# Attention with transposed probabilities: transposes moved from the tensor engine to DMA, value products in f16 halves

## The chip, the cores and the metric

One core of a Trainium2 chip. The metric is device microseconds for one launch of the whole program, median of three runs. The profile comes from one further execution.

## The reference, cut to what matters

A layer norm, an attention block with one key/value head shared by 16 query heads, and a residual, for 8 batches of 512 rows of 512 features. Keys and values are led by one null row; the bias comes from a small network over relative positions.

```python
xn = ln(x, g_norm)                                # (8, 512, 512)
q  = (xn @ Wq).reshape(b, n, 16, 64).transpose(0, 2, 1, 3)
k, v = split(xn @ Wkv)                            # 64 columns each, one head
k, v = [null_k; k], [null_v; v]
q, k = l2norm(q) * q_scale, l2norm(k) * k_scale
sim  = einsum('bhid,bjd->bhij', q, k) * 8.0 + bias # causal mask, null column always seen
attn = softmax(sim, axis=-1)
out  = einsum('bhij,bjd->bhid', attn, v)
y    = x + ln(out.reshape(b, n, 1024) @ Wout, g_out)
```

## The kernel before

Every engine has its own hand-written program; semaphores join them. The outer loop goes over the batches, the inner one over eight *pairs* of heads (`PAIRS`), and one turn of it is a *run*, `run(b, p)`. A run walks through the list `ORDER`, 20 steps, the same on each engine; the tables `FILL`, `DVE_STAGES`, `ACT_STAGES` and `POOL_STAGES` say at which step which other work (the next batch's projections, the output projection of the last batch) is put in. In `run(b, p)` the scores of pair `p + 1` are made while the probabilities of pair `p` are used.

For one pair:

- TensorE makes eight score tiles (`scores`, two heads by four blocks of 128 rows; causal, so 128 to 512 columns), each as two f16 products (L625, L626) into one of three banks `ps_s`.
- VectorE adds bias and mask and takes the row minimum of the negated scores (`add_bias`, L1196) into `pr`, f32, one slot per head, four slots.
- ScalarE takes the exponential in place and sums it (L838). GpSimd subtracts, adds and, once VectorE has inverted the denominator (`invert`, L1203), multiplies the f32 probabilities by it, four instructions a head (`normalise`, L951).
- TensorE transposes the 20 blocks of 128 by 128, f32, against the identity into two banks `ps_pt` (`turn_probs`, L635), five groups a pair. ScalarE drains three of the groups to `pts` (L861), VectorE two (L1239).
- TensorE multiplies with the values, f32, 64 columns of weights a head, both heads into one bank `ps_o` (`weigh_values`, L650). ScalarE takes the fp32r high half out (L848), VectorE the low half (L1242).

Once a batch there are: four turns of x (`xt`), 24 products for keys, values and null scores (`nul`, `kv`), eight query tiles of 12 fp32r products each (`project_q`, L571), and four output tiles of 25 products each (`project_out`, L667 and L672), all into two banks `ps_g`. The four output tiles stand in the three fills of run 0.

All DMAs are issued by SyncE (SP) on one queue, in program order: per run the bias rows (`load_bias`, L458) and the transposing DMA of the f16 query halves (`turn_q`, L467, SBUF to SBUF, 128 partitions by 1024 columns), per batch four loads of x, four of the residual and four stores of 256 KB each.

Of the kernel before, what the change touches and what calls it, by code (L numbers as in the profile page):

```python
# [39 lines left out]
GROUPS = 5  # L40
SBANKS = 3
PSLOTS = 4
# [3 lines left out]
S_ALL = sum(S_N)  # L46


GROUP = [[(0, 0, 0)], [(0, 1, 0), (0, 3, 384)], [(1, 0, 0)], [(1, 1, 0), (1, 3, 384)], [(0, 2, 0), (1, 2, 256)]]

PV_SETS = [[(0, ((0, 0), (2, 0)))], [(1, ((1, 0), (3, 0))), (3, ((1, 384), (3, 384)))], [(2, ((4, 0), (4, 256)))]]
PV_NEEDS = [2, 3, 4]
PV_FREES = {0: 0, 2: 0, 1: 1, 3: 1, 4: 2}
# [5 lines left out]
STEPS = len(ORDER)  # L59
TILE_OF = [(0, 3), (0, 2), (0, 1), (0, 0), (1, 3), (1, 2), (1, 1), (1, 0)]  # L60
# [3 lines left out]
    0: [[('c', 0, -1)], [('c', 1, -1)], [('c', 2, -1), ('c', 3, -1)]],  # L64
    1: [[('q1', 1, 0)], [('q1', 2, 0)], []],
    2: [[('q1', 3, 0)], [], [('xt', 0, 1)]],
    3: [[('xt', 1, 1)], [], [('xt', 2, 1), ('xt', 3, 1)]],
    4: [[('nul', 0, 1), ('kv', 0, 1), ('nn', 0, 1)], [('q0', 0, 1)], [('kvn', 0, 1)]],
    5: [[('q0', 1, 1)], [('q0', 2, 1)], []],
    6: [[('q0', 3, 1)], [], []],  # L70
    7: [[], [('pnt', 0, 0)], [('q1', 0, 1)]],
# [9 lines left out]
}  # L81
ACT_STAGES = {
# [3 lines left out]
}  # L86
POOL_STAGES = {
# [3 lines left out]
}  # L91

DN_AT, PN_AT, DEN_AT, RR_AT, NORM_AT = [5, 10], [5, 17], [5, 15], [9, 18], [9, 19]

QA_AT, QB_AT = 13, 14

PTS_AT = [3, 6, 10, 10, 14]
OH_AT, OL_AT = 19, 19
PT_BY_DVE = (1, 2)
# [14 lines left out]
def pair(b, p):  # L114

    if p >= PAIRS:
        b, p = b + 1, p - PAIRS
    return (b, p) if exists(b) else (None, None)
# [13 lines left out]
def stages(lags, b, p, step):  # L132

    for d in (-1, 0, 1):
        for k in range(3):
            for name, i, batch in fillers(b, p + d, k):
                for s, lag in enumerate(lags.get((name, i), lags.get(name, ()))):
                    if ORDER.index(("fill", k)) + lag + d * STEPS == step:
                        yield name, i, batch, s


def iterations(eng, run):

    def batch(b):
        for p in range(1, PAIRS):
            run(b, p)

    for p in range(1, PAIRS):  # L150
        run(-1, p)
    run(0, 0)
    batch(0)
    run(1, 0)
    with eng.Fori(1, B - 1) as b:
        batch(b)
        run(b + 1, 0)
    batch(B - 1)
    run(B, 0)
# [14 lines left out]
def general_uses():  # L174

    uses = {}
    for b in range(-1, B + 1):
        for p in range(PAIRS):
            for what, k in ORDER:
                if what == "fill":  # L180
                    for name, i, batch in fillers(b, p, k):
                        uses[batch, name, i] = len(uses)
                elif what == "qt" and pair(b, p + 2)[1] == 0:
                    uses[pair(b, p + 2)[0], "kt", 0] = len(uses)
    return uses
# [6 lines left out]
def g_use(b, name, i):  # L192

    if isinstance(b, int):
        k = G_USES[b, name, i]
        return k % 2, k // 2
    k = G_USES[2, name, i] - 2 * G_PER
    return k % 2, b * (G_PER // 2) + k // 2


def build(nc, x, cond, mask, g_norm, Wq, Wkv, q_scale, k_scale, null_bias,
# [8 lines left out]
    with ctx:  # L210
# [27 lines left out]
        nk_row = sb("nk_row", [P, DH])  # L238
        ks_row = sb("ks_row", [P, DH])
# [9 lines left out]
        nt = sb("nt", [H, RW])  # L249
# [4 lines left out]
        vst = sb("vst", [P, T, DH])  # L254
        v = sb("v", [P, T, DH])
        ka = sb("ka", [P, N], F16)
        kb = sb("kb", [P, N], F16)
        mask_u8 = sb("mask_u8", [P, N], U8)
# [3 lines left out]
        qss = sb("qss", [P, HC])  # L262
# [3 lines left out]
        qf = sb("qf", [P, HC, DH])  # L266
        ksq, kh = qsq[:, 0:T, :], qf[:, 0:T, :]
# [4 lines left out]
        qb = [sb(f"qb{i}", [DH + 1, 2, N], F16) for i in range(2)]  # L272
        tb = [sb(f"tb{i}", [P, 2, N]) for i in range(2)]
        pr = sb("pr", [P, HEADSLOTS, S_ALL])
# [25 lines left out]
        ez = pr[:, :, :].rearrange("p a b -> p (a b)")[:, T * D:2 * T * D].rearrange("p (t d) -> p t d", t=T)  # L300
# [4 lines left out]
        stage = [pts[:, 2 * i:2 * i + 2, :].rearrange("p a b -> p (a b)") for i in range(2)]  # L305
        prod = pr[:, :, :].rearrange("p a b -> p (a b)")[:, 2 * T * D:2 * T * D + H * DH]
# [20 lines left out]
        tab_out = [sem("tab_out0"), sem("tab_out1"), sem("tab_out_rest")]; rows_out = sem("rows_out")  # L327
# [15 lines left out]
        dn_ready = sem("dn_ready"); pn_ready = sem("pn_ready"); den_ready = sem("den_ready"); rr_ready = sem("rr_ready")  # L343
        normed = sem("normed"); pnat_ready = sem("pnat_ready"); pt_ps = sem("pt_ps"); pt_drained = [sem("pt_drained0"), sem("pt_drained1")]
# [3 lines left out]
        cmv_ready = sem("cmv_ready"); cve_made = sem("cve_made"); crs_ready = sem("crs_ready"); og_made = sem("og_made")  # L348
# [46 lines left out]
        def _(sp):  # L395
            def load_x(b, tiles):
                for t in tiles:
                    wait(sp, weights, 0 if is_first(b) else 1)
# [9 lines left out]
            for dst, src in ((nk_row[:], cond[0, :]), (s_row[:], q_scale), (ks_row[:], k_scale)):  # L408
# [30 lines left out]
            sp.dma_start(mask_u8[DH:DH + 1, :], mask[0:1, :]).then_inc(mask_in, 16)  # L439
# [3 lines left out]
            def store_table():  # L443
# [833 lines left out]
```

## Time and profile before

| | |
|---|---|
| median of 3 runs (lowest to highest) | 1214.9 us (1212.24 to 1215.8) |
| the profiled execution: its time, its span | 1218.93 us, 1217.1 us |
| busy share of the span: PE, PEld, DVE, ACT, POOL | 83%, 56%, 66%, 49%, 53% |
| chain that ended last: PE, POOL, issue, DVE, ACT, DMA | 48%, 15%, 14%, 13%, 6%, 3% |
| mean granted clock of TensorE | 0.923 |
| DMA queue of SP, share of the 16 engines | 27.3% |

PE is the matmul part of TensorE, PEld its weight loads, POOL is GpSimd. A matmul's modelled end lies behind the start of the next, so the price of one in a stream is read from start to start. The first scores of the eight batches start at 123.9, 241.5, 379.3, 517.8, 656.1, 794.5, 932.6 and 1070.8 us; the stretches below are cut there. A stretch's line has its ends, its length, the busy us of PE, PEld, DVE, ACT and POOL in that order with their instructions, TensorE's granted clock, the DMA share and what it moved.

### The profile page before, as it was taken

The page shows a single profiled execution, that of the slowest core. Times are in us where ns is not written, and L with a number is a line of the kernel's source. Part 1 is how long each engine was busy: PE and PEld are TensorE (multiplying, and loading weights), DVE is VectorE, ACT ScalarE, POOL GpSimd, SP SyncE. Part 2 cuts the span into 40 slices and gives each one's busy share as a digit, 9 for nine tenths or more (in the row PEclk, how much of TensorE's full clock was granted, in tenths as well). Part 3 has the DMA queues.
Part 4 walks back from the last instruction along what each step waited for, and adds up shares of the span by engine and source line. Part 5 has one row for each costly group of instructions (what it writes and reads, how often), then busy time and mean ns, then how long its engine had stood idle before and what let it go on. Part 6 is the DMA issues. An engine that isn't in the chain of part 4 may idle for free.

```text
span 1217.1 us, 21428 instructions
## 1 busy us (share of the span) xinstructions
PE 1012.2 (83%) x5472; PEld 680.7 (56%) x5472; DVE 797.9 (66%) x2118; ACT 599.2 (49%) x1657; POOL 645.5 (53%) x1255
## 2 busy tenths in 40 slices
PE   0654789899888979898788979898788979899788
PEld 0332356576466746576465756566465755567456
DVE  7544576866776476865866566866767566766763
ACT  4242555544556255643556255653556255553660
POOL 5222564745566364744656364754656364754760
PEclk9877888999799988999899988999898998999999
DMA  5108322223313141223313132132312232132311
GB/s 177 43 18 240 89 64 57 51 74 87 79 44 79 55 103 37 52 84 97 78 29 90 47 85 62 44 95 79 82 39 68 71 73 76 44 87 69 79 44 53
DMA packets 106545, 88.97 MB, mean 73 GB/s; under 512 B 72376, under 2 KB 72896, under 8 KB 106448
## 3 DMA queue, kind: packets, MB, share of 16 engines
q1 hardware_dynamic: 106448, 88.03, 27.3%
q14 instruction: 79, 0.65, 0.2%
q8 instruction: 18, 0.29, 0.1%
HBM read 62.80 MB, written 13.67 MB: 63 GB/s over the span
## 4 chain that ended last, share of the span: by engine, by line
PE 48%; POOL 15%; issue 14%; DVE 13%; ACT 6%; DMA 3%; DVEq 1%; ACTq 0%; POOLq 0%; SPq 0%
PE ps_g L672 12%; PE ps_o L650 11%; PE ps_g L571 10%; POOL pr L951 8%; PE ps_pt L635 5%; POOL rq L881 4%; PE ps_s L625 3%; DVE qss L1128 2%; PE ps_s L626 2%; PE ps_g L565 2%; DVE pr L1196 2%; ACT pr L838 2%; ACT qsq L805 2%; DVE pts L1239 1%; DMA xs<-x 1%
## 5 line engine op out<-in xcount | busy, mean ns | idle before, releaser
L838 ACT ACTIVATE pr<-pr,mn 128x512 f32<-128x512 f32 (+3 forms) x512 | 283.6, 555 | 281.8 <-DVE mn L1196 281.1
L951 POOL TENSOR_TENSOR pr<-pr,rr 128x128 f32<-128x128 f32 (+3 forms) x512 | 362.6, 739 | 0.0
L1196 DVE CUSTOM_DVE_ANT_0 pr<-ps_s,tb,nsn 128x512 f32<-128x512 f32 (+3 forms) x512 | 266.8, 546 | 108.8 <-PE ps_s L626 99.2
L635 PE MATMUL ps_pt<-ident,pr 128*128 128x128 f32 x1280 | 209.5, 291 | 88.2 <-DVE pts L1239 61.3
L635 PEld LDWEIGHTS ps_pt<-ident,pr 128*128 128x128 f32 x1280 | 156.2, 149 | 117.3 <-issue 76.2
L650 PE MATMUL ps_o<-pts,v 128*64 128x512 f32 (+3 forms) x1024 | 191.8, 518 | 0.0
L625 PE MATMUL ps_s<-ka,qa 128*128 128x512 f16 (+3 forms) x512 | 156.8, 306 | 27.0 <-DVE mn L1196 19.5
L881 POOL TENSOR_TENSOR rq<-qssg,half 128x8 f32<-128x8 f32 x64 | 105.4, 1647 | 127.8 <-DVE qssg L1131 127.8
L861 ACT ACTIVATE pts<-ps_pt 128x512 f32<-128x512 f32 x192 | 112.0, 583 | 123.3 <-PE ps_o L650 120.8
L626 PE MATMUL ps_s<-kb,qb 65*128 65x512 f16 (+3 forms) x512 | 154.9, 304 | 0.0
L650 PEld LDWEIGHTS ps_o<-pts,v 128*64 128x64 f32 x1024 | 73.4, 158 | 103.1 <-issue 98.0
L571 PE MATMUL ps_g<-wq_hi,xt_hi 128*128 128x512 f32 x256 | 110.2, 430 | 0.2 <-ACT xs L779 0.2
L625 PEld LDWEIGHTS ps_s<-ka,qa 128*128 128x128 f16 x512 | 50.0, 98 | 105.0 <-issue 45.6
L672 PE MATMUL ps_g<-wo_hi,ot_hi 128*128 128x512 f32 x256 | 101.2, 395 | 0.0
L672 PE MATMUL ps_g<-wo_lo,ot_hi 128*128 128x512 f32 x256 | 101.2, 395 | 0.0
L672 PE MATMUL ps_g<-wo_hi,ot_lo 128*128 128x512 f32 x256 | 101.2, 395 | 0.0
L941 POOL TENSOR_TENSOR den<-rs,pn 128x4 f32<-128x4 f32 x128 | 28.3, 221 | 137.2 <-ACT pn L855 136.8
L571 PE MATMUL ps_g<-wq_hi,xt_lo 128*128 128x512 f32 x256 | 100.7, 393 | 0.0
L571 PE MATMUL ps_g<-wq_lo,xt_hi 128*128 128x512 f32 x256 | 100.6, 393 | 0.0
L838 ACT ACTIVATION_READ_ACCUMULATOR pr<-pr,mn 128x1 f32 x512 | 96.0, 187 | 0.0
L1239 DVE COPY pts<-ps_pt 128x512 f32<-128x512 f32 x128 | 86.7, 677 | 2.6 <-PE ps_pt L635 2.5
L1128 DVE TENSOR_REDUCE qss<-qsq 128x8 f32<-128x512 f32 x64 | 43.8, 685 | 59.2 <-ACT qsq L805 58.4
(143 smaller groups left out, 1497.6 us busy)
## 6 DMA issues: line engine op xcount, KB each, us to landing
tb<-bias_table SPq DMA_DIRECT2D x64, 512.0 KB, 3.9
xs<-x SPq DMA_DIRECT2D x32, 256.0 KB, 3.8
res<-x SPq DMA_DIRECT2D x32, 256.0 KB, 3.4
out<-res SPq DMA_DIRECT2D x32, 256.0 KB, 2.0
bias_table<-bias_rows SPq DMA_DIRECT2D x8, 640.0 KB, 11.7
pts<-L_cond_Wq SPq DMA_DIRECT2D x4, 512.0 KB, 5.3
pts<-L_cond_Wout SPq DMA_DIRECT2D x4, 512.0 KB, 4.4
qn<-L_cond_w SPq DMA_DIRECT2D x1, 1024.0 KB, 10.4
```

The lines of the kernel that those rows point to most:

```text
L571: mm = pe.matmul(bank, lhs, rhs, start=i == 0, stop=i == len(pairs) - 1)
L625: pe.matmul(o, qa[p % 2][:, h, rows], ka[:, 0:S_N[t]], start=True, stop=False)
L626: pe.matmul(o, qb[p % 2][:, h, rows], kb[0:DH + 1, 0:S_N[t]], start=False, stop=True).then_inc(qk_ps, 1)
L635: mm = pe.transpose(ps_pt[n % 2][:, col + (t - kb_) * P:col + (t - kb_ + 1) * P], pr[:, slot(p, h), at_:at_ + P], ident[:])
L650: mm = pe.matmul(ps_o[h * DH:(h + 1) * DH, kb_ * P:N], v[:, kb_, :], pts[:, (GROUPS * p + g) % PSLOTS, col:col + w], start=kb_ == 0, stop= ...
L672: mm = pe.matmul(bank[:], o[:, q, rows], w[:, q, :], start=False, stop=q == PAIRS - 1 and o is ot_lo)
L838: act.activation(e, e, ACT.Exp, bias=mn[:, s, t:t + 1], scale=-1.0, accum_out=rs[:, s, t:t + 1]).then_inc(exp_done, 1)
L861: act.activation(pts[:, n % PSLOTS, :], ps_pt[n % 2][:], ACT.Copy).then_inc(pt_drained[n % 2], 1)
L881: pool.tensor_tensor(dst, src, half[:, 0:width], ALU.pow).then_inc(ready, 1)
L951: m = pool.tensor_tensor(e, e, rr[:, s, t:t + 1].broadcast_to([P, S_N[t]]), ALU.mult)
L1196: dve.tensor_tensor_reduce(pr[:, s, S_AT[t]:S_AT[t] + S_N[t]], ps_s[i % SBANKS][:, 0:S_N[t]], tb[p % 2][:, h, off:off + S_N[t]], 1.0, nsn[ ...
L1239: dve.tensor_copy(pts[:, n % PSLOTS, :], ps_pt[n % 2][:]).then_inc(pt_drained[n % 2], 1)
```

## The change: what it does

- The exponentials are no longer multiplied by the inverted denominator. ScalarE copies a head's whole 128 by 1280 exponentials to f16 (`high_half`), GpSimd subtracts that copy for a second f16 half (`low_half`), side by side in `hl[h]`. SP turns `hl[h]` with one transposing DMA a head (`turn_probs`, now SP's): 2560 columns for head 1, 2688 for head 0. `hl` has one buffer a head; `pt0`, `pt1`, where the turned blocks land, have two.
- `normalise`, the transposes on TensorE, the drains of their banks and both `ps_pt` banks are gone. `pr` has one slot a head instead of two.
- The values are scaled per column to f16 halves too. `weigh_values` makes three f16 products (high by high, low by high, high by low), 36 instructions a pair, one run later than before (pair `p - 1` in run `p`), into one of two banks `ps_ob`.
- The inverted denominators, as two f16 parts, ride in the last 128 columns of the next pair's `hl[0]`; `spread_norms` (`rn`) lays them out with eight small products, ScalarE scales and copies them to `rb`, VectorE multiplies the value products by `rb` (`scale_out`), and the high and low halves are made from that.
- The general banks `ps_g` are three; each projection is dealt out in two halves (`c` and `c+`, ...), the output tiles over runs 0 to 2, all of the next batch's query tiles over runs 3 to 7. `ORDER` has 15 steps. ScalarE now also copies the raw queries out of PSUM.

```diff
-ORDER = [('qk', 0), ('qk', 1), ('fill', 0), ('qk', 2), ('pt', 0), ('qk', 3), ('pt', 1), ('qk', 4),
-         ('fill', 1), ('qk', 5), ('pt', 2), ('qk', 6), ('pt', 3), ('qk', 7), ('qt', 0), ('fill', 2),
-         ('pt', 4), ('pv', 0), ('pv', 1), ('pv', 2)]
+PV_RUNS = [[(0, 1, 2, 0), (3, 3, 2, 2)], [(2, 2, 2, 1), (7, 1, 1, 3)], [(5, 3, 2, 2)], [(9, 1, 1, 3)]]
+ORDER = [('qk', 0), ('qk', 1), ('fill', 0), ('qk', 2), ('qk', 3), ('pv', 0), ('fill', 1), ('pv', 1),
+         ('fill', 2), ('qk', 4), ('qk', 5), ('pv', 2), ('qk', 6), ('fill', 3), ('qk', 7)]
 FILL = {
-    0: [[('c', 0, -1)], [('c', 1, -1)], [('c', 2, -1), ('c', 3, -1)]],
...
+    0: [[('rn', 6, -1)], [], [('rn', 7, -1)], [('c', 0, -1), ('c', 1, -1)]],
+    1: [[('c+', 0, -1)], [('xt', 0, 1)], [('xt', 1, 1), ('c+', 1, -1)], [('c', 2, -1), ('c+', 2, -1)]],
+    2: [[('xt', 2, 1), ('c', 3, -1)], [('c+', 3, -1)], [('xt', 3, 1)], [('rn', 0, 0)]],
...
+HI_AT = [7, 17]
+LO_AT = [5, 15]
...
+        hl = [hl_all[:, 2 * S_ALL:4 * S_ALL + P], hl_all[:, 0:2 * S_ALL]]
+        pt0 = sb("pt0", [P, 2, 2 * BLOCKS + 1, P], F16)
+        pt1 = sb("pt1", [P, 2, 2 * BLOCKS, P], F16)
...
+            def turn_probs(b, p, h):                                   # SP
+                wait(sp, pv_done, at(b, PAIRS, p - 1))
+                if not h:
+                    wait(sp, rn_ps, at(b, PAIRS, p - 2))
+                sp.wait_ge(pl_made, at(b, H, 2 * p + h + 1))
+                if not h:
+                    wait(sp, parts_made, at(b, PAIRS, p))
+                sp.dma_start(turned_to(p, h), hl[h], transpose=True).then_inc(pt_in[h][p % 2], 16)
...
+            def weigh_values(b, p, s):                                 # PE
+                bank, (half_p, half_v) = ps_ob[p % OBANKS], ((0, 0), (1, 0), (0, 1))[s]
+                for kb_, runs in enumerate(PV_RUNS):
+                    for i, (first, step, n, q) in enumerate(runs):
+                        for h in range(2):
+                            blocks = turned_to(p, h)[:, BLOCKS * half_p + first:...:step, :]
+                            mm = pe.matmul(bank[h * DH:(h + 1) * DH, q * P:(q + n) * P], v[:, half_v, kb_, :], blocks, ...)
...
+            def high_half(b, p, h):                                    # ACT
+                act.wait_ge(exp_done, at(b, 64, 8 * p + T * (h + 1)))
+                turned(act, *prior(b, p), h)
+                act.activation(hl[h][:, 0:S_ALL], pr[:, h, :], ACT.Copy).then_inc(ph_made, 1)
...
+            def low_half(b, p, h):                                     # POOL
+                pool.wait_ge(ph_made, at(b, H, 2 * p + h + 1))
+                pool.tensor_tensor(hl[h][:, S_ALL:2 * S_ALL], pr[:, h, :], hl[h][:, 0:S_ALL], ALU.subtract).then_inc(pl_made, 1)
...
+            def scale_out(b, p):                                       # DVE
+                dve.wait_ge(pv_done, at(b, PAIRS, p + 1))
+                drained(dve, b, "rn", p)
+                dve.tensor_tensor(rb[:], ps_ob[p % OBANKS][:], rb[:], ALU.mult).then_inc(on_made, 1)
```

## Rows read from the trace of the kernel before

**Rows 1.** Stretches by batch: window, length, busy of five engines, clock, DMA share, GB/s.

```profile
0.00:123.90 123.90, 56.19 (x190) 31.86 (x191) 67.24 (x122) 42.03 (x61) 36.17 (x52) 0.84 0.41 122
...
517.80:656.10 138.30, 121.03 (x674) 82.31 (x674) 94.05 (x255) 70.36 (x202) 77.74 (x154) 0.94 0.26 69
...
1070.80:1217.10 146.30, 126.22 (x708) 87.38 (x708) 85.70 (x231) 65.72 (x193) 70.39 (x146) 0.97 0.25 66
```

**Rows 2.** The chain that ended last, shares of the span by engine.

```profile
PE 48%; POOL 15%; issue 14%; DVE 13%; ACT 6%; DMA 3%; DVEq 1%; ACTq 0%; POOLq 0%; SPq 0%
```

**Rows 3.** Groups by line, batch 3 alone: count | busy us, mean ns | idle before.

```profile
L951 POOL TENSOR_TENSOR pr<-pr,rr 128x128 f32<-128x128 f32 (+1 forms) x64 | 45.4, 740 | 0.0
...
L635 PE MATMUL ps_pt<-ident,pr 128*128 128x128 f32 x160 | 25.6, 286 | 11.4 <-DVE pts L1239 8.3 <-ACT pts L861 3.1
L650 PE MATMUL ps_o<-pts,v 128*64 128x512 f32 (+3 forms) x128 | 24.1, 521 | 0.0
...
L861 ACT ACTIVATE pts<-ps_pt 128x512 f32<-128x512 f32 x24 | 14.0, 582 | 15.6 <-PE ps_o L650 15.6
...
L1239 DVE COPY pts<-ps_pt 128x512 f32<-128x512 f32 x16 | 10.8, 677 | 0.0
...
L1242 DVE TENSOR_TENSOR ot_lo<-ps_o,ot_hi 128x512 fp32r<-128x512 f32 x8 | 5.5, 688 | 3.2 <-ACT ot_hi L848 3.2
...
L1203 DVE RECIPROCAL rr<-den 128x4 f32<-128x4 f32 x16 | 2.8, 174 | 3.0 <-POOL den L941 2.9
```

**Rows 4.** TensorE's matmuls in order of time: start us, us, line, tiles, shape.

```profile
606.95 0.39 PE L625 MATMUL ps_s<-ka,qa 128*128 128x512 f16 x1
607.18 0.38 PE L626 MATMUL ps_s<-kb,qb 65*128 65x512 f16 x1
...
627.99 0.28 PE L625 MATMUL ps_s<-ka,qa 128*128 128x256 f16 x1
628.11 0.28 PE L626 MATMUL ps_s<-kb,qb 65*128 65x256 f16 x1
628.22 0.60 PE L635 MATMUL ps_pt<-ident,pr 128*128 128x128 f32 x4
```

**Rows 5.** The queries' transposing DMA: issue ns and time to landing, lowest, median, highest.

```profile
L467 SPq DMA_TRANSPOSE qa<-qn x64: 1232/1241/3447, 111.8 to 1158.7; - x64
...
DMA to landing us min/median/max: 3.0/4.4/7.8
```

**Rows 6.** Stretches: one transposing DMA; one load of bias rows; before the clock fell.

```profile
309.85:311.35 1.50, 1.50 (x8) 1.12 (x8) 0.54 (x4) 0.99 (x4) 1.50 (x3) 0.50 0.91 175
...
637.80:641.00 3.20, 3.20 (x11) 1.07 (x12) 1.82 (x3) 1.45 (x5) 3.12 (x6) 0.50 0.49 164
...
303.00:308.60 5.60, 2.66 (x16) 1.26 (x14) 5.16 (x14) 3.58 (x12) 3.31 (x8) 1.00 0.02 6
```

**Rows 7.** Groups by shape, whole span: the nearest rows for the two half-making instructions.

```profile
L951 POOL TENSOR_TENSOR pr<-pr,rr 128x512 f32<-128x512 f32 x128 | 137.3, 1073 | 0.0
...
L951 POOL TENSOR_TENSOR pr<-pr,rr 128x128 f32<-128x128 f32 x128 | 51.1, 399 | 0.0
...
L899 POOL TENSOR_TENSOR pr<-pts,nk_row 128x1024 f32<-128x1024 f32 x4 | 12.5, 3117 | 11.0 <-DVE res L1013 10.6 <-DVE nk_row L993 0.4
...
L740 ACT ACTIVATE wo_hi<-pts 128x1024 fp32r<-128x1024 f32 x4 | 4.1, 1044 | 9.3 <-DMA pts<-L_cond_Wout 9.3
```

**Rows 8.** The chain in order of time, its end: start us, us, what.

```profile
1188.21 0.44 PE ps_g L667
1188.65 5.60 PE ps_g L672 x24
...
1211.79 0.71 DVE cbn L1152
```

More of the change, by code:

```diff
@@ L72 @@
+EVICTS = {
+    0: [(6, -1, 6), (7, -1, 11)],
+    1: [],
+    2: [],
+    3: [(0, 0, 0), (1, 0, 6)],
+    4: [(2, 0, 3)],
+    5: [(3, 0, 8)],
+    6: [(4, 0, 6)],
+    7: [(5, 0, 11)],
 }
 DVE_STAGES = {
[5 rows of a table removed]
+    'kv+': [-3],
+    'kvn': [2, 6],
+    'nn': [3],
+    'pnt': [2],
+    'xt': [-7, -3, 5],
+    'c+': [3, 5],
+    'q0+': [2, 7, 10],
+    'q1+': [2, 6, 8],
+    ('c+', 1): [-1, 5],
+    ('xt', 1): [-7, -5, 3],
+    ('q0+', 0): [2, 7, 11],
+    ('q0+', 1): [3, 7, 8],
+    ('c+', 3): [2, 4],
@@ L97 @@
-PTS_AT = [3, 6, 10, 10, 14]
-OH_AT, OL_AT = 19, 19
-PT_BY_DVE = (1, 2)
+    'kvn': [2],
+    'xt': [-11],
+    'c+': [-1],
+    'q0+': [-2, 6],
+    'q1+': [1, 4],
+    ('q0+', 0): [3, 8],
+    ('q1+', 0): [1, 21],
+    ('q1+', 1): [1, 8],
+    ('q0+', 2): [0, 7],
+    ('c+', 1): [0],
+    ('xt', 1): [-9],
+    ('q0+', 1): [-2, 8],
+    ('c+', 2): [0],
+}
+DN_AT = [12]
+PN_AT = [14]
+DEN_AT = [14]
+RR_AT = [20]
+PNAT_AT = [18]
+HI_AT = [7, 17]
+LO_AT = [5, 15]
+KT_AT = 14
+QB_AT = 10
+OL_LAG = 1
@@ L132, in stages, with due @@
 def stages(lags, b, p, step):
-    for d in (-1, 0, 1):
-        for k in range(3):
+    for d in (-2, -1, 0, 1):
+        for k in range(FILLS):
             for name, i, batch in fillers(b, p + d, k):
                 for s, lag in enumerate(lags.get((name, i), lags.get(name, ()))):
-                    if ORDER.index(("fill", k)) + lag + d * STEPS == step:
-                        yield name, i, batch, s
+                    when = ORDER.index(("fill", k)) + lag + d * STEPS
+                    if is_lead_in(b) and p == 0 and d == 0:
+                        when = max(when, 0)
+                    if when == step:
+                        yield name.rstrip('+'), i, batch, s
+def due(steps, b, p, step):
+    for h, s in enumerate(steps):
+        if s % STEPS == step:
+            b_, p_ = pair(b, p + 1 - s // STEPS)
+            if b_ is not None:
+                yield (b_, p_, h) if len(steps) > 1 else (b_, p_)
 def iterations(eng, run):
     def batch(b):
-        for p in range(1, PAIRS):
+        for p in range(PAIRS):
             run(b, p)
-    for p in range(1, PAIRS):
-        run(-1, p)
-    run(0, 0)
+    batch(-1)
     batch(0)
-    run(1, 0)
     with eng.Fori(1, B - 1) as b:
         batch(b)
-        run(b + 1, 0)
     batch(B - 1)
-    run(B, 0)
+    for p in range(T + 1):
+        run(B, p)
 def at(b, per, n):
@@ L181, in general_uses @@
                     for name, i, batch in fillers(b, p, k):
-                        uses[batch, name, i] = len(uses)
-                elif what == "qt" and pair(b, p + 2)[1] == 0:
-                    uses[pair(b, p + 2)[0], "kt", 0] = len(uses)
+                        if not name.endswith("+"):
+                            uses[batch, name, i] = len(uses)
     return uses
@@ L380, in drained, with rows_turned @@
             eng.wait_ge(g_drained[bank], before + 1)
+        def rows_turned(eng, b):
+            last = {}
+            for t in sorted(range(T), key=lambda t: G_USES[2, "xt", t]):
+                last[G_USES[2, "xt", t] % GBANKS] = t
+            for t in last.values():
+                drained(eng, b, "xt", t)
         def claim(eng, b, name, i):
@@ new lines, in weigh_values, with spread_norms @@
+                if s == 2:
+                    mm.then_inc(pv_done, 1)
+            def spread_norms(b, p):
+                bank = claim(pe, b, "rn", p)
+                turned(pe, *following(b, p), 0)
+                for t in range(T):
+                    for h in range(2):
+                        mm = pe.matmul(bank[h * DH:(h + 1) * DH, t * P:(t + 1) * P], pick[:, h * T + t:h * T + t + 1].broadcast_to([4 * T, DH]),
+                                       pt0[0:4 * T, (p + 1) % 2, 2 * BLOCKS, :], start=True, stop=True)
+                mm.then_inc(rn_ps, 1)
@@ L707, in run @@
                 for what, i in ORDER:
-                    if what == "qt" and pair(b, p + 2)[0] is not None:
-                        if pair(b, p + 2)[1] == 0:
-                            turn_k(pair(b, p + 2)[0])
-                    elif what == "qk" and fb is not None:
+                    if what == "qk" and fb is not None:
                         scores(fb, fp, i)
@@ L715, in run @@
                             fill(*f)
-                    elif what == "pt" and exists(b):
-                        turn_probs(b, p, i)
-                    elif what == "pv" and exists(b):
-                        weigh_values(b, p, i)
+                    elif what == "pv" and pair(b, p - 1)[0] is not None:
+                        weigh_values(*pair(b, p - 1), i)
             iterations(pe, run)
@@ L954, in run @@
             def run(b, p):
-                fb, fp = pair(b, p + 1)
                 if is_lead_in(b) and p == 4:
```

599 lines of the change are left out of this document (354 added, 245 removed), and 16 rows, old and new, of tables (ACT_STAGES, DVE_STAGES, FILL, POOL_STAGES).

## The prediction

> **What bounds the kernel now.** I read the stretches by batch first, because the totals mix the lead-in with the loop: after 123.9 us without scores, a batch takes 138.3 us [rows 1]. In it TensorE is busy 121.0 us, VectorE 94.1, GpSimd 77.7, ScalarE 70.4, and the DMA engines 0.26 of the time, 36 us. The chain that ended last says the same: 48% PE, and no other engine over 15% [rows 2]. The groups of one batch then show what the change touches [rows 3]: 160 f32 transposes, 25.6 us busy with 11.4 us of idle time before them, nearly all waits for VectorE's and ScalarE's drains, and 128 records of the f32 value products, 24.1 us. The reader is to see that these 49.7 us lie on the bounding engine, and that the drains (14.0 us of ScalarE, 10.8 of VectorE) stand between one and the other. The DMA engines are three quarters idle.
>
> **The change part by part, in one batch (eight runs).**
>
> *TensorE.* Out: 25.6 + 24.1 = 49.7 us, leaving 71.3. In: per pair three products over the 20 blocks. In a stream a 256-column f16 matmul starts 0.11 to 0.12 us after the one before, a 512-column one 0.23 [rows 4], so a 128-column one is put at 0.056. One product is four slots of 256 and two of 128 columns: 4 x 0.11 + 2 x 0.056 = 0.55 us, three are 1.66, if the two heads, 64 weight columns each, run side by side. They do in the f32 products: 128 records of 521 ns mean are 66.7 us of durations in 24.1 us busy, where the modelled ends alone would not hide so much [rows 3]. That is 13.3 us a batch; one after the other it is 26.5. The eight norm products a pair, 128 columns, add 0.22 (at most 0.45) a pair, 1.8 (3.6). New sum 71.3 + 15.1 = 86.4 us (at most 101.4). It is 34.6 us less, and the 11.4 us of drain waits go as well.
>
> *VectorE.* Out 10.8 (drains) and half of the inversions, 1.4; in `scale_out`, a 512-column instruction like the low half at 0.688, 5.5; two more small ones a pair at 0.174, 2.8; for values, scales and mask about 0.5 net. 94.1 becomes 90.7, 11.3 a run. *ScalarE.* Out 14.0. In: 16 high halves of 1280 columns. The nearest row is the 1024-column copy at 1044 ns [rows 7], so 1.30 us, 20.8; and 16 copies of 512 columns (raw queries, norms) at 0.582, 9.3. 70.4 becomes 86.5, 10.8 a run. *GpSimd.* Out 45.4. In: 16 low halves. With one full operand it takes 1073 ns for 512 columns and 399 for 128, 1.755 ns a column, so 2.42 us for 1280; with two full operands 3117 for 1024, so 3.90 [rows 7]. The low half has two, and I take 3.90. 77.7 becomes 94.7 at most, 11.8 a run.
>
> *DMA.* This is the resource that the change loads. One 256 KB transposing DMA of 1024 columns moved at 175 GB/s with a share of 0.91 over 1.50 us: 1.37 us of all 16 engines. A 512 KB load of bias rows took 0.49 of 3.20, 1.57 us [rows 6]. A pair's new DMAs are 20 and 21 blocks of 128 columns: 41/8 x 1.37 = 7.0 us. With the queries' 1.4, the bias's 1.6 and twelve 256 KB transfers a batch at 0.8 each, 1.2 a run, the engines are busy 11.2 us a run, where they were 4.5.
>
> The Trainium skill (Advanced Engine Details and Errata, section X-Bar Transpose (TRN2)) says that transposing DMAs are as fast as regular ones, at 350 to 400 GB/s. Here the transposing DMA moved 256 KB in 1.37 us, 191 GB/s, where the regular load's 512 KB in 1.57 are 334; the trace does not bear the rule out at this size, and a run by it has its own place below.
>
> *The ring around `hl[h]`.* It has one buffer a head, so a run can't be shorter than: landing of the old halves, high half, low half, issue. Landing is not shown for 2560 columns. The 1024-column one lands after 3.0 us at best and 4.4 in the median [rows 5], of which 1.4 is data; 2.5 times the data is 3.5. So 1.6 + 3.5 = 5.1 at the low end; 3.0 + 3.5 = 6.5 with the median, which I take as the nearest; and 8.4 if the issue instruction, 1.24 us for 8 blocks [rows 5], grows with the blocks to 3.1 before any data moves. Ring: 6.5 + 1.3 + 3.9 = 11.7 us, from 5.1 + 1.3 + 2.4 = 8.8 to 8.4 + 1.3 + 4.0 = 13.7. On top comes queueing. SP is one queue in program order: behind a half that waits for its low half stand the other head's half, the stores and the next run's bias and queries. A half that finds the engines in another transfer waits for the rest of it: 3.5 squared over twice a run of 13.4 is 0.5, the same for the others together 0.2, for SP's own issue of 3.1 us 0.4. ScalarE's high half stands behind an exponential, GpSimd's low half behind a root: 0.6. Together 1.7.
>
> *An ordinary run:* ring 11.7 + 1.7 = **13.4 us**. TensorE's (86.4 - 17)/7 = 9.9, VectorE's 11.3, ScalarE's 10.8, GpSimd's 11.8 and the DMA engines' 11.2 lie beside it. If the ring were shorter, VectorE and GpSimd would be late next, at 11.3 to 11.8.
>
> *Run 1* holds 51 of the 100 output products. 24 of them took 5.60 us [rows 8], 0.233 each: 11.9; with two turns of x 1.3, scores 2.2 and values 1.7, 17.1 us at full clock, and at the loop's granted 0.94 [rows 1] 18.1. TensorE bounds this run, 4.7 above the ordinary.
>
> *Ends.* Lead-in: 123.9 as now, plus 5 for three query tiles (36 products, 8.4 us) that move ahead of the first batch; TensorE was busy only 56 of those 123.9 us [rows 1], so it may be 0 to 8. Tail after the last scores: exponential 0.6, high 1.3, low 3.9, landing 6.5, values 1.7, scaling and halves 2.6, the 100 output products 23.2 in a row as now, and from the end of the last to the end of the span 5.3 as now (1188.2 to 1211.8, then to 1217.1) [rows 1, 8]: 45.1.
>
> *Sum:* 123.9 + 5 + 64 runs x 13.4 + 7 x 4.7 (run 1 of the first batch has no output tiles) + 45.1 = 1064.5 us of span, against 1217.1. In general 206.9 + 64 x run. The profiled execution took 1218.93, 1.8 above its span and 4.0 above the median of 1214.9, so the median forecast is 1064.5 - 2.2 = **1062 us**.
>
> **The rivals.**
>
> 1. *The halves move at the regular rate.* 655 KB at the bias rows' price is 2.0 us instead of 3.5; the ring is 11.7 - 1.5 + 1.7 = 11.9, next to GpSimd's 11.8. 206.9 + 64 x 11.9 - 2.2 = 966 us. For it: the DMA rows at hand are short and may hold a start-up. Against it: the share was 0.91 while it ran, so the engines were busy, not starting. The Trainium skill's rule just named would give this case.
> 2. *All upper ends of the ring.* 13.7 + 1.7 = 15.4 a run: 1190 us. For it: the issue instruction's 1.24 us; landings reached 7.8 [rows 5] in a queue a quarter full.
> 3. *Slower: the halves queue behind each other.* The engines are at 11.2 us of a 13.4 us run. If each landing waits out the other head's 3.5 us and the bias rows' 1.6, instead of the 1.7, a run is 11.7 + 5.1 = 16.8: 1280 us. It decides from a run of (1217.1 - 206.9)/64 = 15.8 us. For it: one queue, program order, transposes issued back to back when SP falls behind. Against: the two heads' rings are half a run apart by their place in `ORDER`.
> 4. *TensorE's clock.* It is granted 0.94 now. It fell to 0.50, the 1.2 GHz level, after 5.6 us in which TensorE was busy 2.7, and stayed there through 1.5 us in which it was at work all the time [rows 1, 6]. With idle time between bursts of every ordinary run it may sit at the low level more. At 0.65 the 9.9 us become 9.9 x 0.94/0.65 = 14.3, and with a part of the waits a run is 14.8: 1152 us. Against: its busy share falls only from 121.0/138.3 = 0.87 to 86.4/112 = 0.77.
> 5. *The value products don't run side by side.* TensorE needs 13 us more a batch, all of it under the ring but in run 1 (1.7 x 7): 1074 us. It moves nothing and stays inside the forecast.
>
> **How the numbers follow.** Forecast (runs of 12.4 to 14.4 us, 998 to 1126 us) 0.55; rival 1 0.15; rival 2 0.10; rival 3 0.10; rival 4 0.07; the rest, of unknown size, 0.03. The range of 8 in 10 takes the forecast, rival 4, most of rival 1 and half of rival 2: 955 to 1190. What a measurement of this kernel can tell from no change is 0.3%, 3.6 us. Faster by more: all but rival 3, a corner of rival 2 and part of the rest, 0.87; within 0.02; slower 0.11.
>
> **What would show it.** Right: transposes and drains gone, value products near 1.7 us a pair; an ordinary run of 13 to 14 us and run 1 near 18 between first scores; DMA share near 0.8 in the loop; ScalarE's high halves waiting for a landing, or GpSimd busy at 3.9 us a low half. Landings of about 6.5 us confirm the ring; 5 or less with a share near 0.6 rival 1; over 9 rival 3. A granted clock under 0.8 is rival 4. The forecast is wrong if VectorE or TensorE, not the ring, ends the waits of ordinary runs.

## The result: slower, by 4.4%

| | before | after |
|---|---|---|
| median of 4 runs (lowest to highest) | 1213.57 us (1208.76 to 1215.8) | 1270.84 us (1256.37 to 1272.72) |
| ratio, 95% interval | | 1.0441 (1.0401 to 1.0481) |
| the profiled execution: its time, its span | 1218.93, 1217.1 us | 1271.63, 1269.8 us |
| mean granted clock of TensorE | 0.923 | 0.843 |
| VectorE busy | 797.9 us | 955.5 us |
| DMA queue of SP, share of the 16 engines | 27.3% | 57.0% |

The forecast was 1062 us, with a range of 955 to 1190 and a chance of 0.87 that the kernel gets faster. The measured time lies above all of the range. Rival 3 gave nearly this time, 1280 us, but it is not what happened: the halves land after 5.8 us at most, where its sign was over 9.

The first scores of the batches of after start at 126.6, 251.5, 391.9, 538.2, 682.0, 828.2, 971.9 and 1114.4 us. The stretch of batch 3 answers to [rows 1]; the columns are the same, busy us of PE, PEld, DVE, ACT and POOL, then clock, DMA share and GB/s.

```profile
538.20:682.00 143.80, 112.50 (x738) 75.07 (x739) 113.97 (x260) 85.12 (x203) 72.09 (x81) 0.87 0.59 141
```

A batch takes 143.8 us for 138.3 [rows 1]. TensorE has 8.5 us less to do in it, and VectorE, from which the change was to take 3 us, has 20 us more. No engine is full: TensorE is busy 78%, VectorE 79%. The groups of batch 3 by line, count | busy us, mean ns | idle before, say where VectorE's time went; they answer to [rows 3].

```profile
L1123 POOL TENSOR_TENSOR hl<-pr,hl 128x1280 f16<-128x1280 f32 x16 | 42.9, 2679 | 26.2 <-ACT hl L1035 26.2
...
L778 PE MATMUL ps_s<-ka,qa 128*128 128x512 f16 (+1 forms) x65 | 22.2, 346 | 32.4 <-DVE mn L1400 22.5 <-ACT kb L1025 9.8
...
L1035 ACT ACTIVATE hl<-pr 128x1280 f16<-128x1280 f32 x16 | 20.2, 1261 | 0.1
...
L1451 DVE COPY qb<-qa 64x1024 f16<-64x1024 f16 x8 | 13.0, 1621 | 0.0
...
L1419 DVE TENSOR_SCALAR hl<-rr 128x8 f16<-128x8 f32 x8 | 8.5, 1064 | 1.1
```

Three things are to be seen. The copy of the query rows takes 1621 ns; in the trace of before the same copy had a median of 546. An instruction on 8 columns takes 1064 ns in the mean, where its shortest in this trace takes 171. And TensorE sits idle 22.5 us of the batch ahead of its scores until VectorE has taken the row minimum (L1400) and so freed a bank. Over the whole span these waits are 178.1 us (what waited, for what, us in all, times, longest):

```profile
PE ps_s L778 <- DVE mn L1400: 178.1, 102, 4.7
```

The prediction named this as its own sign of being wrong: VectorE, not the ring, ends the waits. ScalarE's high halves, on the other hand, waited 0.1 us for anything: the ring that the forecast rests on does not bind.

The order of time shows one such place. Columns: start us, us, engine, line, tiles, shape, and idle time with what ended it.

```profile
568.03 2.61 POOL L1123 TENSOR_TENSOR hl<-pr,hl 128x1280 f16<-128x1280 f32 x1 [2.40 <-ACT hl L1035]
...
568.46 0.22 PE L779 MATMUL ps_s<-kb,qb 65*128 65x128 f16 x1
568.64 2.28 DVE L1451 COPY qb<-qa 64x1024 f16<-64x1024 f16 x1
...
570.85 0.67 DVE L1407 TENSOR_TENSOR rb<-ps_o,rb 128x512 f32<-128x512 f32 x1
571.45 0.46 DVE L1400 CUSTOM_DVE_ANT_0 pr<-ps_s,tb,nsn 128x256 f32<-128x256 f32 x1
...
571.98 0.61 PE L778 MATMUL ps_s<-ka,qa 128*128 128x512 f16 x1 [3.29 <-DVE mn L1400]
```

GpSimd's low half runs from 568.03 to 570.64. VectorE's copy starts at 568.64 and ends 0.28 us after the low half, at 570.92. The scaling of the outputs (L1407) and the eviction of a score tile (L1400) stand behind the copy, and TensorE waits 3.29 us until the tile is out; 1.87 of these are the copy's 2.28 us beyond the 0.41 that it takes undisturbed. This is no single case: of the 64 copies of the trace 46 started inside a low half, and each of them ended 0.27 to 0.28 us after it; the other 18 took 410 to 418 ns. What follows is also slower, by the stretches before and behind the wait:

```profile
563.00:568.40 5.40, 5.40 (x25) 4.13 (x23) 5.08 (x8) 3.52 (x8) 2.92 (x5) 1.00 0.47 108
571.98:577.70 5.72, 5.49 (x14) 3.56 (x15) 4.11 (x13) 3.57 (x11) 1.77 (x6) 0.50 1.03 230
```

The granted clock is 1.00 (the 2.4 GHz level) in 5.4 us of unbroken work, and 0.50 (1.2 GHz) in the 5.7 us behind the idle 3.3 us.

### The profile page after: what moved, and what is told of

Its sections match the earlier page's. It is cut to its first block and busy times, and to the rows that moved or that the text cites. A ratio compares the mean times of both kernels' runs of the same rounds, so it can differ in the third digit from the quotient of the medians.

```text
span 1269.8 us, 21995 instructions
## 1 busy us (share of the span) xinstructions
PE 952.2 (75%) x5984; PEld 626.1 (49%) x5984; DVE 955.5 (75%) x2161; ACT 717.2 (56%) x1665; POOL 602.3 (47%) x679
## 5 line engine op out<-in xcount | busy, mean ns | idle before, releaser
L1123 POOL TENSOR_TENSOR hl<-pr,hl 128x1280 f16<-128x1280 f32 x128 | 341.5, 2668 | 205.1 <-ACT hl L1035 204.8
L1400 DVE CUSTOM_DVE_ANT_0 pr<-ps_s,tb,nsn 128x512 f32<-128x512 f32 (+3 forms) x512 | 267.5, 546 | 128.5 <-PE ps_s L779 100.5
L778 PE MATMUL ps_s<-ka,qa 128*128 128x512 f16 (+3 forms) x512 | 178.4, 353 | 218.2 <-DVE mn L1400 178.1
L795 PE MATMUL ps_o<-pt,v 128*64 128x256 f16 (+1 forms) x2304 | 173.2, 305 | 4.8 <-issue 4.8
L1035 ACT ACTIVATE hl<-pr 128x1280 f16<-128x1280 f32 x128 | 161.4, 1261 | 1.4 <-DMA pt<-hl 0.7
L795 PEld LDWEIGHTS ps_o<-pt,v 128*64 128x64 f16 x2304 | 125.1, 131 | 56.2 <-issue 45.0
L716 PE MATMUL ps_g<-wq_hi,xt_hi 128*128 128x512 f32 x256 | 114.0, 446 | 0.0
L1451 DVE COPY qb<-qa 64x1024 f16<-64x1024 f16 x64 | 98.9, 1545 | 0.0
L1016 ACT ACTIVATE ot_hi<-rb 128x512 fp32r<-128x512 f32 x64 | 40.2, 629 | 80.8 <-DVE rb L1407 80.8
L1419 DVE TENSOR_SCALAR hl<-rr 128x8 f16<-128x8 f32 x64 | 67.2, 1050 | 12.5 <-DMA pt<-hl 3.7
L1335 DVE TENSOR_TENSOR qf<-qf,rq 128x512 f32<-128x512 f32 x64 | 61.0, 953 | 8.0 <-POOL rq L1055 8.0
L1411 DVE TENSOR_TENSOR ot_lo<-rb,ot_hi 128x512 fp32r<-128x512 f32 x64 | 51.6, 806 | 18.2 <-ACT ot_hi L1016 16.6
```

The source lines that it names most:

```text
L716: mm = pe.matmul(bank, *pairs[i], start=i == 0, stop=i == 2 * n - 1)
L778: pe.matmul(o, qa[p % 2][:, h, rows], ka[:, 0:S_N[t]], start=True, stop=False)
L795: mm = pe.matmul(bank[h * DH:(h + 1) * DH, q * P:(q + n) * P], v[:, half_v, kb_, :], blocks, start=s == 0 and kb_ == 0 and i == 0, stop=s ...
L1035: act.activation(hl[h][:, 0:S_ALL], pr[:, h, :], ACT.Copy).then_inc(ph_made, 1)
L1123: pool.tensor_tensor(hl[h][:, S_ALL:2 * S_ALL], pr[:, h, :], hl[h][:, 0:S_ALL], ALU.subtract).then_inc(pl_made, 1)
L1400: dve.tensor_tensor_reduce(pr[:, h, S_AT[t]:S_AT[t] + S_N[t]], ps_s[i % SBANKS][:, 0:S_N[t]], tb[p % 2][:, h, off:off + S_N[t]], 1.0, nsn[ ...
```

## The experiments

**The theory.** An instruction of VectorE that meets GpSimd's 2.6 us low half is held until that has ended, if it is of certain kinds; VectorE works in program order, so the scores behind it are evicted late, TensorE waits for a bank, and its clock falls. The rivals, by their numbers in the expectations: 1, the ring of landing, high half and low half, and so the length of the way from high half to low half; 2, the order of the steps, with the work dealt out in halves; in one run 3, the DMA traffic. They are not the rivals of the prediction. Each run is set against runs of before on the same chip, and the ratios of the runs are compared.

**low_in_four.**

```diff
-                pool.tensor_tensor(hl[h][:, S_ALL:2 * S_ALL], pr[:, h, :], hl[h][:, 0:S_ALL], ALU.subtract).then_inc(pl_made, 1)
+                w = S_ALL // 4
+                for k in range(4):
+                    a = pool.tensor_tensor(hl[h][:, S_ALL + k * w:S_ALL + (k + 1) * w], pr[:, h, k * w:(k + 1) * w],
+                                           hl[h][:, k * w:(k + 1) * w], ALU.subtract)
+                a.then_inc(pl_made, 1)
```

> The 1280-column low half on GpSimd goes as four instructions of 320 columns in a row; nothing else changes. Theory (VectorE's stretched instructions stand still for the whole of GpSimd's one 2.63 us instruction): the longest stretched copy and parts instruction falls from 2.3 to 2.6 us to about 0.2 to 0.6 us plus 0.66 us, VectorE's busy time from 955 us to 830 to 880 us, and the time from 1271 us to 1120 to 1200 us. Rival 1 (the ring of landing, high half, low half): the ring does not get shorter, so 1265 to 1300 us. Rival 2 (the work dealt out in halves, PE's order, sets the run): VectorE's busy time falls and the time stays above 1240 us. If GpSimd holds VectorE off for any work, in one piece or four, VectorE's busy time stays at 930 to 955 us and so does the time.

Measured: 1171.8 us, 0.9663 of before (0.963 to 0.9696); VectorE busy 836.1 us, its copy 600 ns in the mean and 985 at most. A piece took GpSimd 893 ns in the mean where a quarter of the whole is 0.66 us. Lowest, median and highest tell two causes apart:

```profile
L1125 POOL TENSOR_TENSOR hl<-pr,hl x512: 781/796/1639, 131.6 to 1126.5; 128x320 f16<-128x320 f32 x171
```

The shortest piece takes 781 ns already, so about 0.12 us is the price of a piece; the rest of the mean comes from the longer ones, 28% of the pieces, each of which began while an instruction of VectorE was running (the copy in 54 of 143), so that GpSimd is also held by VectorE. The times are the theory's; the ring got longer and the kernel faster by a thirteenth of the time, so the ring was not the bound.

**low_a_tenth.** The same line with `w = S_ALL if is_first(b) and p == 0 else 128` columns.

> The low half on GpSimd covers 128 of its 1280 columns from the second pair on (the other columns keep the first pair's low half; the transposing DMA and the products still work on all of them). Theory (stretched VectorE): VectorE's busy time falls from 955 us to 770 to 810 us, and the time to 1060 to 1150 us. Rival 1 (the ring): some 2.3 us less for each half, 64 runs, so about 1271 - 64 x 2.3 = 1124 us with VectorE's busy time wherever it may be. Rival 2 (order and halves): above 1220 us. Rival 3 (DMA traffic beside the loads): 1250 to 1275 us, as the traffic is the same.

Measured: 1080.2 us, 0.8901 (0.8871 to 0.8931); VectorE busy 758.4 us. The traffic is the same, at a DMA share of 67.7%, so the DMA rival is out. But the time lies within 44 us of the ring's 1124, and this run alone does not part theory from ring. The run leaves out nine tenths of the low half.

**parts_elsewhere, qb_by_scalar.** The two instructions that are stretched most, L1419 with L1421 and L1451, go to other engines:

```diff
-                dve.tensor_scalar(rr_parts[:, 0], rr[...], RSCALE, None, ALU.mult).then_inc(rhi_made, 1)
...
-                dve.scalar_tensor_tensor(rr_parts[:, 1], rr[...], RSCALE, rr_parts[:, 0], ALU.mult, ALU.subtract
...
+                act.activation(rrs[:], rr[...], ACT.Copy, scale=RSCALE)
+                act.activation(rr_parts[:, 0], rr[...], ACT.Copy, scale=RSCALE).then_inc(rhi_made, 1)
...
+                pool.tensor_tensor(rr_parts[:, 1], rrs[:], rr_parts[:, 0], ALU.subtract).then_inc(parts_made, 1)
```

```diff
-                        dve.tensor_copy(qb[qp % 2][0:DH], qa[qp % 2][0:DH]).then_inc(qb_ready, 1)
...
+                        act.activation(qb[qp % 2][0:DH], qa[qp % 2][0:DH], ACT.Copy).then_inc(qb_ready, 1)
```

> The two 8-column halves of the reciprocals (together 96 us of VectorE's busy time) are made by ScalarE (two copies) and GpSimd (one subtraction) in place of VectorE. Theory (stretched VectorE): VectorE's busy time falls by 60 to 100 us, to 855 to 895 us, and the time by 30 to 80 us, to 1190 to 1240 us, unless the next VectorE instruction in the line meets the same low half and waits in its place: then VectorE's busy time falls by under 40 us. Rival 1 (the ring): within 10 us of 1271, or more, as ScalarE's two small copies stand before the high half. Rival 2 (order): above 1255 us.

> The copy of the query rows (64 partitions x 1024, f16; 99 us of VectorE's busy time, 41 us before the change) is made by ScalarE at the same step. Theory (stretched VectorE): VectorE's busy time falls by 70 to 100 us to 855 to 885 us, ScalarE's rises by 64 x 1.04 = 67 us, and the time falls by 30 to 80 us to 1190 to 1240 us. Rival 1 (the ring, of which ScalarE's high half is a part): 1271 us or up to 64 x 1.04 = 67 us more. Rival 2 (order): above 1255 us.

Measured: 1238.0 us, 1.0188 (1.0141 to 1.0235), VectorE busy 867.9; and 1239.3 us, 1.0208 (1.0169 to 1.0247), VectorE busy 882.7. Both as the theory had it, near its upper ends: in the first the copy still took 1145 ns in the mean, and the transposing DMAs took 5.0 us to land instead of 4.2 (see four_and_parts); in the second TensorE waited 80.0 us for the copy, now behind ScalarE's exponentials. (L1419 and L1421 are busy 103.4 us in after, 67.2 + 36.2, and not the 96 of the expectation.)

**low_in_eight, low_by_scalar.** Eight pieces of 160 columns; and, for the low half, a second copy like the high half by ScalarE, which leaves out the subtraction.

> The low half as eight GpSimd instructions of 160 columns. Four took 893 ns each, 3.57 us in all, against 2.67 us for one. Theory (VectorE stands still for as long as one GpSimd instruction lasts): VectorE's busy time falls on from 836 us (four pieces) to 790 to 820 us, while a whole low half grows to 4.0 to 5.0 us; the time goes to 1130 to 1175 us, by VectorE, as the ring of 4.2 + 1.3 + 4.5 = 10.0 us is still under the 18 us of a run. Rival 1 (the ring sets the run): above 1185 us, as each half takes some 0.7 us longer. Rival 2 (order): 1165 to 1180 us, no change.

> ScalarE writes the low half's place by a second copy of the exponentials (the subtraction is left out, so what lies there is no low half); GpSimd has none of it. All other traffic and products stay. Theory: VectorE's busy time is that of the tenth of a low half, 755 to 775 us, ScalarE's grows by 128 x 1.26 = 161 us to 875 us, and the time is 1070 to 1130 us. Rival 1 (the ring, 4.2 + 1.3 + 1.3 us, against 4.2 + 1.3 + 2.7 us after and 4.2 + 1.3 + 0.5 us with a tenth): half way between a tenth's 1080 us and 1271 us, so about 1135 to 1200 us. Rival 2 (ScalarE becomes the bound as its copies stand in line before the exponentials): above 1150 us with VectorE's busy time under 775 us.

Measured: 1201.3 us, 0.990 (0.9856 to 0.9944), VectorE busy 805.2, a low half 8 x 549 = 4.39 us; and 1148.5 us, 0.9455 (0.9409 to 0.9502), VectorE busy 752.7. The theory's times are missed in both, and both lie in the ranges of rival 1. VectorE's busy time fell about as the theory said, but with eight pieces VectorE waited 50.5 us for low halves, and with ScalarE's second copy the exponentials stood behind it. So the length of the way from high half to low half may count as well, once it grows.

**four_and_moved, eight_and_moved.** The edits of low_in_four (or eight), parts_elsewhere and qb_by_scalar together.

> Three edits together: the low half in four pieces, the copy of the query rows by ScalarE, the reciprocals' halves by ScalarE and GpSimd. Theory: VectorE's busy time falls from 836 us by 38 + 62 us less what moves on to the next instruction in line, to 735 to 775 us; the time from 1172 us to 1110 to 1150 us. Rival 1 (the ring, lengthened by ScalarE's copies): 1172 us or more. Rival 2 (order): 1160 to 1180 us.

> The same three edits with eight pieces. Theory: VectorE's busy time 720 to 760 us, the time 1095 to 1145 us. Rival 1 (the ring): 10 to 50 us above the same with four pieces. Rival 2 (order): as the same with four pieces within 5 us.

Measured: 1203.2 us, 0.9917 (0.9889 to 0.9945), and 1223.9 us, 1.0097 (1.0065 to 1.0129), with VectorE busy 755.4 and 733.7 us. The theory is wrong in both, and rival 1 is right: there is little work left on VectorE, and they are slower than four pieces alone. TensorE waited 53.5 and 74.0 us for ScalarE's copy, and the transposing DMAs took 5.0 us to land where they took 4.2 before.

**tenth_and_delay.** This one parts the hold from the length. Ahead of the tenth, GpSimd raises 12 columns to a power, into a tile that nothing reads:

```diff
+                wait(pool, junk_made, at(b, H, 2 * p + h))
+                pool.tensor_tensor(junk[:, 0:12], ones[:, 0:12], half[:, 0:12], ALU.pow).then_inc(junk_made, 1)
```

> As the run with a tenth of the low half (1080 us), and ahead of each tenth GpSimd raises 12 columns to a power, of which 8 take 1.65 us, so that high half to low half is again as long as with the whole low half (2.2 + 0.5 us), but on 12 columns. Theory (VectorE stands still while GpSimd works through long columns in SBUF, and is not held by the power, beside which its instructions kept their 413, 172 and 690 ns): VectorE's busy time stays at 755 to 790 us and the time at 1080 to 1115 us. Rival 1 (the length of the ring is what cost 191 us): 1200 to 1275 us at a busy time of VectorE under 790 us. If the power holds VectorE off as well: busy time above 850 us and the time above 1150 us. Half and half: near 1175 us.

Measured: 1100.8 us, 0.907 (0.9035 to 0.9105), VectorE busy 761.1. The groups of that run, GpSimd's two and VectorE's copy and parts:

```profile
L1128 POOL TENSOR_TENSOR junk<-ones,half 128x12 f32<-128x12 f32 x128 | 293.3, 2292 | 129.0 <-ACT hl L1037 128.2
...
L1129 POOL TENSOR_TENSOR hl<-pr,hl 128x128 f16<-128x128 f32 (+1 forms) x128 | 64.2, 502 | 0.0
```

```profile
L1457 DVE COPY qb<-qa 64x1024 f16<-64x1024 f16 x64 | 28.8, 450 | 0.9 <-DMA qa<-qn 0.9
...
L1425 DVE TENSOR_SCALAR hl<-rr 128x8 f16<-128x8 f32 x64 | 12.0, 188 | 17.3 <-DMA pt<-hl 8.9
L1427 DVE SCALAR_TENSOR_TENSOR hl<-rr,hl 128x8 f16<-128x8 f32 x64 | 11.3, 176 | 9.9 <-DVE hl L1425 8.6
```

GpSimd needs 2.29 + 0.50 = 2.79 us between the high half and the issue of the DMA, more than the 2.67 of after, and is busy 614.8 us, as in after (602.3). Only VectorE goes free: 450, 188 and 176 ns for 1545, 1050 and 566. That is worth (1.0441 - 0.907) x 1212 = 166 us, 1212 being a run of before. TensorE's waits for the row minimum fall from 178.1 us to 85.6:

```profile
PE ps_s L780 <- DVE mn L1406: 85.6, 95, 5.5
```

Its busy time falls as well: the same 5984 matmuls take 900.9 us at a granted clock of 0.884, where they took 952.2 at 0.843. The length that is then left costs (0.907 - 0.8901) x 1212 = 20 us.

**moved_from_under.** `RR_AT` from 20 to 21, `QB_AT` from 10 to 6, `PNAT_AT` from 18 to 25.

> No work is added, removed or shortened: VectorE's copy of the query rows goes from step 10 to step 6 and its reciprocals' halves from step 5 to step 6, ahead of where head 0's low half runs (11 to 14 us after a run's first eviction), and GpSimd's null product behind the low half. Theory (it is who meets the low half that counts): of VectorE's 955 us 40 to 110 us go, and as many or half as many from the time: 1160 to 1240 us. Rival 1 (the ring): 1265 to 1290 us, as the halves are later, not earlier. Rival 2 (order): any time from 1250 to 1290 us, with no tie to VectorE's busy time.

Measured: 1281.6 us, 1.0587 (1.0521 to 1.0653), VectorE busy 908.8. The theory's time is missed, and the measured one lies in the ranges of both rivals: 47 us left VectorE's busy time, but the copy now stood ahead of its data, and other instructions met the low half in its place (the output's low half 1087 ns in the mean, for 806).

```profile
L1451 DVE COPY qb<-qa 64x1024 f16<-64x1024 f16 x64 | 50.8, 793 | 47.4 <-DMA qa<-qn 47.3
```

The 47.4 us of idle time ahead of it are a new wait that this run added, so it does not decide between theory and rivals.

**four_and_parts.** As parts_elsewhere with four pieces, but with the new 32-byte tile `rrs` allocated behind all others and not ahead of `hl` and `pt`.

> The low half in four pieces, and the reciprocals' halves by ScalarE and GpSimd; the 32 bytes that this needs stand behind all other tiles, where they stood ahead of the halves in the runs in which a transposing DMA took 5.0 us in place of 4.2 us. Theory: VectorE's busy time falls from 836 us to 770 to 800 us and the time from 1172 us to 1130 to 1160 us; the landing is back at 4.2 us. If the tiles' place has nothing to do with the landing, it stays at 5.0 us. Rival 1 (the ring, with two small copies more ahead of the high half): 1175 us or more. Rival 2 (order): 1165 to 1180 us.

Measured: 1177.4 us, 0.9702 (0.9666 to 0.9737), VectorE busy 792.2, landing 4.2 us. The landing's part of the expectation holds. The theory's time does not come, and the measured one lies in the ranges of both rivals: ScalarE's two copies made the scaling on VectorE wait 17.1 us for ScalarE.

**tenth_and_long_delay, four_and_reciprocals.** The delay with 16 columns; and four pieces, with the parts made without ScalarE:

```diff
+                pool.tensor_tensor(dens[:], den[:, s:s + 2, :], down[:], ALU.mult).then_inc(dens_made, 1)
...
+                dve.reciprocal(rrs[:], dens[:])
...
+                    dve.reciprocal(rr_parts[:, 0], dens[:]).then_inc(rhi_made, 1)
...
+                pool.tensor_tensor(rr_parts[:, 1], rrs[:], rr_parts[:, 0], ALU.subtract).then_inc(parts_made, 1)
```

> As tenth_and_delay (1101 us), with 16 columns raised to a power ahead of each tenth: about 2.9 + 0.5 us, near the 3.57 us that four pieces of 893 ns take, with VectorE left alone. If what is left between four pieces (1172 us, VectorE busy 836 us) and a tenth (1080 us, 758 us) is the pieces' hold on VectorE, the time is 1100 to 1125 us. If it is the longer stretch from high half to low half, 1150 us or more. By the slope so far, 21 us for 2.2 us more a half, 3.4 us would cost some 27 to 30 us: 1107 to 1112 us.

> The low half in four pieces; VectorE makes the first halves of the reciprocals by two more reciprocals of the scaled-down denominators (in no run did a reciprocal of VectorE take over 203 ns beside a low half), GpSimd scales the denominators and subtracts for the second halves. Theory: VectorE's busy time falls from 836 us by 62 us, less 2 x 64 x 0.2 = 25 us for the reciprocals, to 795 to 810 us, and the time, without ScalarE's two copies that stood in its line, from 1172 us to 1135 to 1165 us. If GpSimd's two small instructions more and the added waits cost as much as they free: 1165 to 1185 us.

Measured: 1131.2 us, 0.9327 (0.9299 to 0.9356), VectorE busy 757.0, with 2.95 + 0.50 = 3.45 us a half; and 1162.8 us, 0.9579 (0.955 to 0.9608), VectorE busy 795.8. The first lies 6 us above the theory's upper end: the length costs more than its slope from 2.8 us on. Of the 92 us between four pieces and a tenth, (0.9327 - 0.8901) x 1212 = 52 are length, and 41 are left for the hold and for the 0.12 us by which the four pieces (3.57 us) are longer still. The second is as expected, and the fastest kernel of the study that does all of the work: 4.2% under before and 8% under after.

## Why the prediction was wrong, step by step

*The step that failed* is "An ordinary run: ring 11.7 + 1.7 = 13.4 us ... VectorE's 11.3 ... lie beside it". VectorE's 11.3 us were put together from durations that held beside GpSimd's normalising instructions of before, 1073 ns and shorter [rows 7]. The change replaced them by single instructions of 2.63 us, and a VectorE instruction of the wrong kind that meets one lasts until it has ended. In batch 3 VectorE was busy 114.0 us, 14.2 a run, and did not lie beside the rest: TensorE stood waiting for it. What GpSimd does to VectorE was in no term and no rival, though the trace of before showed it: there the copy's lowest, median and highest durations were these.

```profile
L1233 DVE COPY qb<-qa x64: 410/546/1106, 118.9 to 1168.3; 64x1024 f16<-64x1024 f16 x64
```

A copy of fixed size that takes 410 to 1106 ns is held by something, and the trace says by what: 17 of these copies took 410 to 420 ns, and each of the other 47 ended 0.28 us behind one of GpSimd's multiplications (L951). In after (lowest, median and highest again):

```profile
L1451 DVE COPY qb<-qa x64: 410/1816/2326, 121.5 to 1215.2; 64x1024 f16<-64x1024 f16 x64
```

The Trainium skill states this. "SBUF — State Buffer", section "SBUF: two separate sides", says that VectorE and GpSimd share one pair of ports to SBUF, and that an instruction of VectorE in a mode that uses two ports, or with two inputs in SBUF while that of GpSimd reads SBUF too, and one of GpSimd shut each other out for a whole instruction. The trace of after agrees, with the 46 copies that ended 0.27 to 0.28 us behind a low half. The stretched instructions here are copies and scalings from SBUF, of which no trace shows the mode, and operations with two inputs in SBUF; the eviction of the scores, with one input in PSUM, kept a mean of 544 to 547 ns in every run. The rule speaks against a long GpSimd instruction, and it should have been a rival.

*The ring.* Too long in all its parts: landing 4.2 us for 6.5 (the issue 2.63, not 3.1), the low half 2.63 for 3.90 (the nearest row was the one-operand rate, 2.42), the high half 1.26 for 1.30; 8.1 us for 11.7. It bounds nothing in after.

*TensorE.* "leaving 71.3" is wrong as well. The 25.6 and 24.1 us of [rows 3] are busy times of groups that overlap: with the groups not shown they add up to some 183 us where TensorE was busy 121.0. Taken out whole, they were counted too high. The stretch of batch 3 without the hold, in low_a_tenth, shows what the change does to TensorE at nearly the clock of before:

```profile
466.50:585.90 119.40, 105.18 (x737) 70.45 (x737) 88.13 (x260) 84.55 (x203) 36.55 (x81) 0.93 0.71 170
```

105.2 us, 15.8 less than before and not 34.6 less; the group of the value products is busy 19.1 us, for 13.3. TensorE is busy 88% there, as it was before (121.0 of 138.3), and a run takes 14.9 us. So TensorE, not the ring, is the likely next bound, which no run tested, and that the forecast's 1062 us lies near this run's 1080 is chance.

*What held.* VectorE 90.7 a batch: 88.1 without the hold. ScalarE 86.5: 85.1. DMA engines 11.2 us a run: 0.59 x 143.8/8 = 10.6. The two heads' value products side by side: yes, the 12 of one product in 0.74 us, where one after the other they are 1.1 by the prediction's prices. The lead-in, 5 longer: 2.7.

*The prediction's rivals.* 1 and 2 are about a ring that does not bind. Rival 3's landings over 9 us did not come (5.8 at most). Rival 4's clock fell, to 0.87 in batch 3, but as a consequence: with the hold gone it is 0.93 in low_a_tenth, at the same products. The order of the steps needed no change for the 166 us.

What stays open: by which way the length costs time between 2.8 us and 4.4 us a half (31 us from 2.79 to 3.45). VectorE's evictions wait for the low half, as `pr` has one slot a head, and these waits grew with the length, from 6.2 us in tenth_and_delay to 15.5 in tenth_and_long_delay and 50.5 in low_in_eight, but no run took this wait away alone.

## What to carry to other kernels

Before work is joined into one long GpSimd instruction, list what VectorE runs beside it, and look at the spread of the durations of fixed-size VectorE instructions: long ones that end a fixed time behind an instruction of GpSimd are the sign. Then price the long instruction twice, on its own engine and on whoever it meets, or cut it; here four pieces were better than one and than eight. And take work off a pipelined engine by the length of the stretch that it frees, not by the busy time of its group.

## What the runs showed of the hardware

- *Not every GpSimd instruction holds VectorE.* Beside GpSimd's power on 16 columns, 2.90 us long, VectorE keeps its pace: in tenth_and_long_delay the copy took 409 to 418 ns in all 64 cases, 56 of them wholly inside a power, and the two 8-column instructions of the parts began and ended within it:

```profile
509.80 2.90 POOL L1128 TENSOR_TENSOR junk<-ones,half 128x16 f32<-128x16 f32 x1 [1.99 <-ACT hl L1037]
...
509.88 0.17 DVE L1425 TENSOR_SCALAR hl<-rr 128x8 f16<-128x8 f32 x1
...
510.20 0.17 DVE L1427 SCALAR_TENSOR_TENSOR hl<-rr,hl 128x8 f16<-128x8 f32 x1 [0.15 <-DVE hl L1425]
```

  The Trainium skill's rule quoted above speaks of the whole instruction; by that neither of the two, which took up to 2612 and 2570 ns beside the low half of after, could have ended before 512.7. This run does not bear it out for the power.
- *The time of a transposing DMA went with the place of its tiles.* With a 32-byte tile more ahead of `hl` and `pt` (parts_elsewhere, four_and_moved and eight_and_moved), issue and landing grew by 0.5 and 0.8 us; with that tile behind them they were as in after. Why is not shown. The issues of after, of parts_elsewhere and of four_and_parts, lowest, median and highest ns:

```profile
L584 SPq DMA_TRANSPOSE pt<-hl x128: 2342/2628/3167, 143.2 to 1231.9; - x128
```

```profile
L585 SPq DMA_TRANSPOSE pt<-hl x128: 2937/3160/3965, 142.6 to 1197.8; - x128
```

```profile
L585 SPq DMA_TRANSPOSE pt<-hl x128: 2348/2635/4299, 142.2 to 1138.3; - x128
```
